# Scan of an attention RNN: the x part of the logits added by VectorE instead of by an identity matmul, with the second group of sequences on partitions 32 to 63

### What is the reference?

```python
def step(carry, x):
    h, stopped = carry
    stop = jnp.logical_or(stopped, jnp.mean(x) == 0)
    logits = jnp.concatenate([x, h]) @ W_attn.T + b_attn
    aw = jax.nn.softmax(logits)
    applied = aw @ enc
    comb = jax.nn.relu(jnp.concatenate([x, applied]) @ W_comb.T + b_comb)
    h_new = jnp.tanh(comb @ W_ih.T + b_ih + h @ W_hh.T + b_hh)
    out = h_new @ W_out.T + b_out
...
x = x + _L0_xcond_ref(_layernorm(x, axis=-1), cond_1024, ctx_1024, ...)
x = x + _L0_ffn_ref(...)
x = x + _L1_xcond_ref(...)
x = x + _L1_ffn_ref(...)
```

### What was edited?

The identity matmul that put `XL` of the step into the logits' PSUM bank is gone; the h part alone is written there. VectorE adds `XL` while it reads PSUM, writes the logits to an SBUF tile, and takes the negated maximum from that tile; ScalarE's Exp reads the same tile. Since VectorE adds `XL` rows 32 to 63 for the second group, that group's logits, exponentials, `spread` and their small columns lie on partitions 32 to 63, and `parity` has 64 partitions instead of 32, filled by 33 calls of affine_select instead of 17.

```diff
-        parity = sb("parity", [BG, 2, NS])
+        parity = sb("parity", [NB, 2, NS])
...
-            [sb(f"{n}{g}", [BG] + more) for g in range(2)] for n, more in (
+            [sb(f"{n}{g}", [NB] + more)[g * BG:(g + 1) * BG] for g in range(2)] for n, more in (
...
+        logits = [ring[4][g][g * BG:(g + 1) * BG, 0:NS] for g in range(2)]
...
-        psL = [bank[g][0:BG, 0:NS] for g in range(2)]
+        psL = [bank[g][g * BG:(g + 1) * BG, 0:NS] for g in range(2)]
...
             own(pool.memset(parity[:], 0.0))
-            for k in range(BG // 2 + 1):
+            for k in range(NB // 2 + 1):
                 own(pool.affine_select(out=parity[:], in_=parity[:], compare_op=ALU.not_equal, fill=1.0,
                                        base=-2 * k, pattern=[[-1, 2], [0, NS]], channel_multiplier=1))
...
                 if begin:
                     dve.wait_ge(S(f"logits_ready{a}"), ta_ + 1)
-                    dve.tensor_reduce(nmax[a][:], psL[a], AX_X, ALU.max, negate=True)\
+                    own(tt(logits[a], psL[a], XL[a * BG:(a + 1) * BG, ds(ta_, 1), :].rearrange("p a l -> p (a l)"),
+                           ALU.add))
+                    dve.tensor_reduce(nmax[a], logits[a], AX_X, ALU.max, negate=True)\
                         .then_inc(S(f"max_ready{a}"), 1)
...
-                    act.activation(expd[b][:], psL[b], ACT.Exp, bias=nmax[b][:], accum_out=esum[b][:])\
+                    act.activation(expd[b], logits[b], ACT.Exp, bias=nmax[b], accum_out=esum[b])\
...
             def pair(a, ta_, b, tb_, end, begin):
-                if begin:
-                    mm(psL[a], ident[:, a * BG:(a + 1) * BG], one(XL, ta_), start=True, stop=False)
                 if b is not None:
                     wait_apart(pe, S(f"spread_ready{b}"), tb_ + 1)
-                    pe.transpose(psT[b], spread[b][:].rearrange("b a l -> b (a l)"),
-                                 ident[0:BG, 0:BG]).then_inc(S(f"turned{b}"), 1)
+                    pe.transpose(psT[b], spread[b].rearrange("b a l -> b (a l)"),
+                                 ident[b * BG:(b + 1) * BG, b * BG:(b + 1) * BG]).then_inc(S(f"turned{b}"), 1)
...
-                    mm(psL[a], h[a][:], wat[:, 1, :], start=False, stop=True).then_inc(S(f"logits_ready{a}"), 1)
+                    mm(psL[a], h[a][:], wat[:, 1, :], start=True, stop=True).then_inc(S(f"logits_ready{a}"), 1)
```

More of the change, by code:

```diff
@@ L1297, in pair @@
                     dve.wait_ge(S(f"exp_ready{b}"), tb_ + 1)
-                    own(dve.reciprocal(rsum[b][:], esum[b][:]))
-                    stt(spread[b][:], expd[b][:].unsqueeze(1).to_broadcast([BG, 2, NS]), rsum[b][:],
-                        parity[:], ALU.mult, ALU.mult).then_inc(S(f"spread_ready{b}"), 1)
+                    own(dve.reciprocal(rsum[b], esum[b]))
+                    stt(spread[b], expd[b].unsqueeze(1).to_broadcast([BG, 2, NS]), rsum[b],
+                        parity[b * BG:(b + 1) * BG], ALU.mult, ALU.mult).then_inc(S(f"spread_ready{b}"), 1)
                 if end:
@@ L1320, in _ @@
             with dve.Fori(1, NS) as t:
-                own.loop(t - 1, 6)
+                own.loop(t - 1, 8)
                 pair(0, t, 1, t - 1, True, True)
                 pair(1, t, 0, t, True, True)
-                own.end(NS - 1, 6)
+                own.end(NS - 1, 8)
             pair(0, NS, 1, NS - 1, True, False)
```

### What did one profiled run look like?

One profiled execution on the slowest core, in us unless ns is written; L12 is line 12 of the kernel. 1 busy time (PEld: TensorE's weight loads), 2 busy tenths in 40 slices (PEclk: granted clock), 3 DMA queues, 4 the chain that ended last, 5 costly groups with the idle time before them and its releaser, 6 DMA issues. The chain is left out here.

```text
span 1449.7 us, 38660 instructions
## 1 busy us (share of the span) xinstructions
PE 1108.8 (76%) x12308; PEld 894.4 (62%) x12308; DVE 838.4 (58%) x3184; ACT 607.5 (42%) x1680; POOL 505.8 (35%) x990
## 2 busy tenths in 40 slices
PE   2249999999999978486575555655554599999997
PEld 2148888888888867234454334434433488888886
DVE  7665444455444455748656576576585455555554
ACT  2623333333333335344667667567565322222221
POOL 8317777772000013001764474474475200000000
PEclk9565555555555555578786655575675599999999
DMA  3000000000000010103000000000000000000001
GB/s 152 1 0 1 0 0 0 0 0 0 0 0 0 0 44 0 59 1 146 0 0 1 1 0 1 1 1 1 1 1 1 0 1 0 0 0 0 0 0 58
DMA packets 2434, 17.08 MB, mean 12 GB/s; under 512 B 848, under 2 KB 976, under 8 KB 1360
## 3 DMA queue, kind: packets, MB, share of 16 engines
q1 hardware_dynamic: 2384, 16.52, 2.9%
HBM read 14.42 MB, written 2.10 MB: 11 GB/s over the span
## 5 line engine op out<-in xcount | busy, mean ns | idle before, releaser
L1418 PE MATMUL bank<-awb,W1B 128*128 128x4 f16 x6144 | 204.8, 167 | 0.5 <-DVE awb L1310 0.5
L1418 PEld LDWEIGHTS bank<-awb,W1B 128*128 128x128 bf16 x6144 | 183.7, 105 | 32.4 <-issue 21.3
L1048 PE MATMUL bank<-zT_high_,weights_halves 128*128 x512 | 166.3, 406 | 11.0 <-ACTq L279 11.0
L351 ACT ACTIVATE ring<-R,nm,rs 128x128 f32<-128x128 f32 (+1 forms) x320 | 131.5, 482 | 96.1 <-POOL nm L338 79.4
L840 ACT ACTIVATE ring<-bank 128x512 f32<-128x512 f32 x128 | 76.7, 599 | 222.3 <-PE bank L1048 222.3
L335 POOL TENSOR_SCALAR nm<-mv 128x4 f32<-128x4 f32 x104 | 31.9, 307 | 359.1 <-DVE mv L328 352.6
L360 PE MATMUL bank<-ident,ring 128*128 128x128 f32 x288 | 68.8, 384 | 97.3 <-ACT ring L351 91.4
L1372 ACT ACTIVATE h<-bank,b_h 128x32 f32<-128x32 f32 x128 | 36.8, 288 | 235.1 <-PE bank L1433 235.1
L675 DVE TENSOR_TENSOR ring<-ring,bank 128x512 f32<-128x512 f32 x128 | 88.1, 688 | 72.9 <-PE bank L1048 60.6
L360 PEld LDWEIGHTS bank<-ident,ring 128*128 128x128 f32 x288 | 48.8, 200 | 129.0 <-issue 81.2
L1041 PEld LDWEIGHTS bank<-W1B,ring 128*128 128x128 f32 x1024 | 122.9, 191 | 4.5
(11 more groups left out here) (264 smaller groups left out, 2335.1 us busy)
## 6 DMA issues: line engine op xcount, KB each, us to landing
X<-x_dram SPq DMA_DIRECT2D x1, 2048.0 KB, 7.8
R<-ctxT_dram SPq DMA_DIRECT2D x1, 2048.0 KB, 12.3
R<-ctx_tok_dram SPq DMA_DIRECT2D x1, 2048.0 KB, 7.8
R<-condb_dram SPq DMA_DIRECT2D x1, 2048.0 KB, 8.2
W1B<-wgu_dram SPq DMA_DIRECT2D x1, 2048.0 KB, 12.7
out_dram<-X SPq DMA_DIRECT2D x1, 2048.0 KB, 6.3
W1B<-wgf_dram SPq DMA_DIRECT2D x1, 1024.0 KB, 5.5
W1B<-wdn_dram SPq DMA_DIRECT2D x1, 1024.0 KB, 14.6
```

The source lines that it names most:

```text
L351: last = act.activation(dst[:, q * C:(q + 1) * C], one(src, j), ACT.Identity, bias=nm[w][u][:, q:q + 1], scale=rs[w][u][:, q:q + 1])
L1048: last = mm(ps, wgu2[w_][:, e, at:at + P], zT2[z_][:, ds(n * 512, 512)], start=(i == 0), stop=(i == 2))
L1418: last = mm(psC[g][:, 4 * p:4 * p + 4], EWp[i][:, g * (BG // 2) + p, :], awb[g][:, 2 * p:2 * p + 2, :].rearrange("p b k -> p (b k)"), star ...
```

### How fast was the old version?

| what | value |
|---|---|
| median of three runs | 1449.2 us (1449.18 to 1449.83) |
| span of the profiled execution | 1449.7 us |
| PE busy over the span | 1108.8 us (76%) |
| DVE busy over the span | 838.4 us (58%) |
| ACT busy over the span | 607.5 us (42%) |
| POOL busy over the span | 505.8 us (35%) |
| scan, 120 to 480 us: PE, DVE, ACT busy | 359.87, 174.54, 114.86 of 360 us |
| scan, 120 to 480 us: granted TensorE clock | 0.50 |
| one slot of the scan, start of a `comb` weight load to the next | 3.34 us |

### What was expected?

The prediction took GpSimd's constants to decide the start and a loop of latency, not TensorE's queue, to bound the scan. It summed 1449.2 + 12.3 (start) + 13 (scan) = 1474.5 us, range 1463 to 1485, chance of slower 0.94.

### What happened to the run time?

Slower: a run takes 3.1% more time than it did.

The changed kernel takes 1493.7 us (median of four runs, 1493.5 to 1495.7) against 1449.5 us of the kernel before beside it: 44.2 us more, ratio 1.0306 with a 95% interval of 1.0292 to 1.0321. It is slower, as forecast, but by more than forecast: 1493.7 us lies above the range of 1463 to 1485 us.

What follows compares the result with a forecast made beforehand.

Steps and rivals of the forecast that it cites:

- the scan alone: 128 slots of the scan: add's cost less the removal's gain, net +0.10 us each, +13 us in all.
- The start of the kernel: Phase 1 up to the square root of the variance: added affine_selects delay it, 12.3 us staying after slack.
- 16.7 us: GpSimd's constants at the start: 16 added affine_selects at 1.04 us each delay their release and the split behind it.
- The slack of 4.35 us: ScalarE's idle time waiting for VectorE before the square root of the variance; it swallows 4.35 of the 16.7 us.
- The gain of the removal: Scan: without the identity matmul the comb weight load no longer stands behind the transpose, at most 0.14 us a slot.
- the strong counter-case: Scan: TensorE's queue bounds the slot, 0.35 us goes in each, -45 us, total 1416.5 us; chance of faster 0.05.
- the sentence that the kernel before was bound by the loop of waits: Scan: TensorE looks full, but latency from comb matmul to next comb matmul bounds the slot; the identity matmul is outside.
- The price of the add: Scan loop: 0.20 us for VectorE's add plus about 0.04 until the maximum may start, 0.24 us a slot.
- the bounds: Scan, net change per slot: from 0, if maximum and Exp are quicker from SBUF, to +0.15 us.

### Why was the prediction wrong in size and right in direction?

The change made the kernel 44.2 us slower (1449.5 to 1493.7 us), against +25 us forecast. The main cause: it puts VectorE's add, and three costs that come with it, into the loop of waits that links one slot of the scan (one step of one group of sequences) to the next: comb matmul, tanh, logits matmul, add, maximum, Exp, `spread`, comb reduce and relu on VectorE, next comb matmul. With GpSimd idle a slot went from 3.34 to 3.61 us: +0.25 for the add and the wait behind it, +0.12 because its address comes from a register, +0.04 because Exp reads SBUF, +0.06 because the second group lies on partitions 32 to 63, and only -0.20 for the identity matmul. 128 slots of +0.265 are 33.9 us. Beside GpSimd's work the slot takes 0.11 us more still, in about 65 slots (241 us of 3.72 each), 7.2 us, and the scan starts 2.0 us later: 43.1 of the 43.4 us by which it ends later. For the scan alone +13 us were forecast and +41.4 found.

**The start of the kernel: +12.3 us forecast, +2.0 found.** The prediction charged each of the 16 added affine_selects the 1.04 us that the first 17 had taken, 16.7 us. That mean was not a price but a mixture: of the 17, the median took 0.58 us, the shortest 0.28 and the longest 4.53 us, beside VectorE instructions of 4.42 us on two SBUF operands. The added ones run after those; the last 11 took 0.42 us each, and the constants came 6.9 us later. GpSimd's parts of the split of the context product, which follow, took 1.15 us where they had taken 1.29: most no longer ran beside VectorE's 30 additions, which were over earlier (14.95 us where they had taken 26.39). So the split's last piece on ScalarE came only 5.7 us later. The slack of 4.35 us before the square root of the variance was read rightly, and 5.7 - 4.35 = 1.4 us is about the 1.3 us by which the root came later. The term that failed here is the 16.7 us. A price from one engine's row does not hold where two engines slow each other. The Trainium skill, "SBUF — State Buffer", section "Who interferes with whom", says that VectorE and GpSimd share a port pair that the one who has it keeps for the whole instruction, and that a VectorE instruction with two SBUF inputs contends with GpSimd's reads. The select of 4.53 us beside 4.42 us of VectorE agrees.

**The gain of the removal: at most 0.14 us a slot forecast, 0.20 found in quiet slots.** Named rightly were what bounds it (the comb load no longer stands behind the transpose: 0.43 to 0.29 us from relu to load, 0.135 of the 0.20) and that the strong counter-case, 45 us for a TensorE queue that alone is the limit, would not come: with the identity matmul left out and nothing added the kernel took 1436.4 us, 14 us less. Missed was that the attention weights, too, come earlier, so that the logits load follows the comb load after 1.01 and not 1.08 us. Wrong was the sentence that the kernel before was bound by the loop of waits: with the identity matmul out, that loop alone took 3.14 us. What took 3.34 us was TensorE's instructions in their order, with the hand-over to VectorE and back between the transpose and the attention matmuls. The identity matmul had its place there, 0.35 us ahead of the transpose's load at 458.01:

```profile
457.66 0.18 PEld L1426 LDWEIGHTS bank<-R,ident 128*32 128x32 f32 x2
```

Without it that order would take 3.34 - 0.35 = 2.99 us, an estimate from these rows, so the loop of 3.14 us became the limit and only 0.20 us came back. The slack of 0.20 us had also hidden GpSimd's interference: before, the slot was 3.34 us beside a working GpSimd as well as beside an idle one, though beside a working one the comb reduce started 0.33 us after `spread` and not 0.27; the comb load made up for it and followed the relu after 0.37 and not 0.43 us. A delay of up to 0.20 us in the loop cost nothing before; now it costs its full length. That is why the removal brought 14 us and not 128 x 0.20 = 26, and why the changed kernel pays 0.11 us a slot while GpSimd works: with GpSimd's loop over the quotients cut from 32 turns to 2 it took 1488.8 us, 5.7 us less.

**The price of the add: 0.24 us a slot forecast, 0.25 found, but the step that failed was to take it for all.** Three costs stood in the diff and were not read there:

- The x part was read by TensorE at an address from the loop's register, in an instruction that was not in the loop of waits. On VectorE the same address costs 0.12 us between the logits matmul and the add (0.58 us in the loop against 0.46 in the slot just ahead of it, where it is constant). With a fixed address (always the x part of step 0) the kernel took 1478.9 us, 15.7 us less.
- The prediction let the bounds reach to zero because maximum and Exp might be quicker from SBUF. The maximum stayed at 0.21 us, and Exp went from 0.30 to 0.35. With the sum written back into PSUM, Exp was 0.30 again and the kernel took 1490.9 us.
- Partitions 32 to 63 were given no price. The comb reduce starts 0.37 us after the second group's `spread` and not 0.27, in every second slot. With both groups on partitions 0 to 31, which halves the cost of the address too and takes back the start, the kernel took 1475.6 us. The Trainium skill, "VectorE: DVE Perf Modes", section "Two Vector instructions with no wait between them", says that a VectorE instruction whose input or output starts in another group of 32 partitions than the last one's in the same memory starts only when all earlier ones have finished. The trace agrees: `spread` writes partitions 32 to 63, the reduce that follows writes from partition 0, and its early start is gone; in the first group's slot it is there.

With all three undone the kernel took 1463.4 us, +13.1 us. That is the +13 us which the prediction gave to the scan, but not for its reasons, and so by luck: some 7 us are 128 x 0.05 (0.25 - 0.20) and 7 us are GpSimd's interference, 0.12 us in about 60 slots, which the prediction did not have.

Left open: how the 3.7 us that the write back into PSUM saved divide between Exp and noise in the times.

### What carries over to other kernels?

Before a matmul is traded for an instruction of another engine, write out the loop of waits step by step and compare its sum with the queue of the engine that seems full: what the removal gives is only the difference, and a small interference that this slack had hidden appears when it is gone. Price an instruction that moves to another engine with all that it carries: where its address comes from, which memory its reader then reads, and on which partitions its neighbours lie; in a loop of 128 slots each of 0.05 to 0.12 us counted here. A mean over instructions that run beside another engine's is no price for more of them: look at the shortest, the median and what ran beside the longest.

### What did the runs show of the hardware that was not expected?

- A VectorE instruction in a loop whose address comes from a register started 0.12 us later than the same one at a constant address (0.58 and 0.46 us after the load of the matmul it waited for), with one more instruction of the sequencer ahead of it; where two of them read the same slice in one turn, only one had that instruction and paid.
- ScalarE's Exp of 32 x 64 took 0.35 us from SBUF and 0.30 us from PSUM.
- VectorE's comb reduce, which writes from partition 0, lost its early start behind a `spread` on partitions 32 to 63: 0.37 us start to start and not 0.27.
- Beside GpSimd's arithmetic `spread` (two SBUF operands) took 403 ns and not 340, and the relu 289 and not 241, while the reduce from PSUM stayed at 215; an affine_select took 0.28 us at its shortest and 4.53 us beside VectorE's long instructions.
